# Another order of TensorE's products in the steps of a Mamba-style layer with a mixture of experts

**Trace summary.** How to read it: one execution, slowest core, us unless ns; L and a number is a source line. 1 busy time by engine, 2 the same in 40 slices (tenths; PEclk the granted TensorE clock), 3 DMA queues, 4 the chain that set the end, 5 groups by cost and what they waited for, 6 DMA issues and landing times.

```text
span 584.2 us, 10300 instructions; the slowest of 8 cores (582.9 to 584.2 us)
## 1 busy us (share of the span) xinstructions
PE 573.0 (98%) x3626; PEld 494.1 (85%) x3626; DVE 443.9 (76%) x696; ACT 477.6 (82%) x784; POOL 379.9 (65%) x264
## 2 busy tenths in 40 slices
PE   7999999999999999999999999999999999999996
PEld 7788788888888888888888888888888888888884
DVE  6978767788776967779676967679677887678976
ACT  4799798896889788896899868897988968899722
POOL 3337657787677657796577767776577876776621
PEclk9999999999999999999999999999999999999989
DMA  7787736565477645656655854558355654780000
GB/s 190 227 197 186 206 103 175 143 159 160 125 157 158 163 119 146 146 161 162 135 160 163 255 152 130 143 147 196 95 175 145 165 146 127 163 172 11 0 1 36
DMA packets 27730, 84.70 MB, mean 145 GB/s; under 512 B 3616, under 2 KB 4640, under 8 KB 27552
## 3 DMA queue, kind: packets, MB, share of 16 engines
q1 hardware_dynamic: 27680, 84.06, 55.5%
HBM read 83.26 MB, written 0.79 MB: 144 GB/s over the span
## 4 chain that ended last, share of the span: by engine, by line
PE 90%; ACT 3%; DVE 3%; POOL 1%; issue 1%; DMA 1%; POOLq 0%; DVEq 0%; ACTq 0%
PE pA L481 49%; PE pO L580 14%; PE pY L552 5%; PE pI L565 5%; PE pA L535 5%; PE pA L524 5%; PE pA L541 2%; PE pO L481 1%; PE pO L632 1%; DVE conv_b L1208 1%; PE pA L666 1%; ACT Wc L939 1%; PE pA L641 1%; DMA xin<-in_x 1%; PE pI L756 0%
## 5 line engine op out<-in xcount | busy, mean ns | idle before, releaser
L481 PE MATMUL pA<-xT,Wc 128*128 128x256 f32 (+2 forms) x1692 | 320.2, 342 | 0.9 <-DVE conv_b L1208 0.8
L481 PEld LDWEIGHTS pA<-xT,Wc 128*128 128x128 f32 x1692 | 261.6, 188 | 40.2 <-issue 5.1
L1642 POOL TENSOR_TENSOR Wc<-raw,Wc 128x1024 fp32r<-128x1024 f32 x70 | 167.6, 2400 | 142.6 <-ACT Wc L939 131.7
L1208 DVE SCALAR_TENSOR_TENSOR conv<-pA,par,conv 128x511 f32<-128x511 f32 x186 | 137.8, 747 | 9.6 <-ACT conv L883 5.1
L1180 DVE SCALAR_TENSOR_TENSOR Wo<-raw,par,Wo 128x512 fp32r<-128x512 f32 x64 | 62.1, 1007 | 60.2 <-ACT Wo L958 60.2
L580 PE MATMUL pO<-Wo,gT 128*128 128x512 f32 x360 | 91.3, 402 | 0.3 <-issue 0.3
L883 ACT ACTIVATE conv<-pA,par 128x512 f32<-128x512 f32 x62 | 48.1, 776 | 51.4 <-PE pA L481 51.3
L918 ACT ACTIVATE S<-S,neg 128x128 f32<-128x128 f32 x256 | 78.0, 389 | 0.0
L580 PEld LDWEIGHTS pO<-Wo,gT 128*128 128x128 f32 x360 | 65.7, 189 | 14.2 <-issue 0.5
L1236 DVE TENSOR_TENSOR S<-S,Gm 128x1024 f32<-128x1024 f32 x32 | 48.4, 1513 | 34.4 <-ACT S L924 34.3
L939 ACT ACTIVATE Wc<-raw 128x1024 fp32r<-128x1024 f32 x71 | 73.8, 1049 | 0.0
(11 more groups left out here) (197 smaller groups left out, 708.0 us busy)
## 6 DMA issues: line engine op xcount, KB each, us to landing
raw<-in_wc SPq DMA_DIRECT2D x71, 512.0 KB, 5.3
raw<-in_wo SPq DMA_DIRECT2D x32, 512.0 KB, 5.4
S<-scratch_cum SPq DMA_DIRECT2D x32, 512.0 KB, 6.5
ecb<-scratch_ec SPq DMA_DIRECT2D x64, 128.0 KB, 6.6
xin<-in_x SPq DMA_DIRECT2D x4, 256.0 KB, 4.0
base<-in_base SPq DMA_DIRECT2D x1, 1024.0 KB, 8.7
raw<-in_wc SPq DMA_DIRECT2D x2, 256.0 KB, 6.9
out<-acc SPq DMA_DIRECT2D x2, 256.0 KB, 2.0
```

What stands on the lines that cost most here:

```text
L481: mm = pe.matmul(dst, Wc[:, w % NW, wl, part, k, :], xT[:, xl, k, first:end], start=(m == 0), stop=(m == 3 * KT - 1))
L1208: ins = dve.scalar_tensor_tensor(out=dst[:, skip:], in0=bank_of[kind, q][:, halo + skip - s:halo + width - s], scalar=tap_of(kind, q, TAPS ...
L1642: pool.tensor_tensor(Wc[:, w % NW, 1, :, :, :].rearrange("p t k c -> p (t k c)"), raw[:, n % NRAW, :, :].rearrange("p t c -> p (t c)"), Wc ...
```

**Timings so far.**

| | before |
|---|---|
| median of 3 runs | 586.29 us |
| profiled execution | 586.18 us |
| its span, slowest core (cores 582.9 to 584.2) | 584.2 us |
| PE busy (matmuls) | 573.0 us, 98% |
| PEld busy (weight loads) | 494.1 us, 85% |
| DVE / ACT / POOL busy | 443.9 / 477.6 / 379.9 us |
| share of PE in the chain of waits | 90% |
| DMA, mean | 145 GB/s |

**Task.**

```python
proj = layernorm(x) @ in_proj_w.T                 # gate, x, B, C, dt
xBC = silu(conv4(xBC) + conv_b)                   # 4 taps along the sequence
scores = C @ B.T * exp(cum_i - cum_j) * mask * dt # per head, within a chunk
y_intra = scores @ x                              # products within
state = decay * state + (B * dt * fall).T @ x     # carried state
y_inter = (C * exp(cum)) @ state                  # products across
g = (y_intra + y_inter + D * x) * silu(gate)
out = rmsnorm_per_group(g) * norm_w @ out_w.T     # output
x = x + layernorm(out);  x = x + layernorm(ffn(layernorm(x)))   # 8 experts, top 2, LoRA
```

**Change tried.** For steps 2 to ND-3, TensorE's order becomes: turns, x, both halves of gate, carried state, products within, (b, c, scores where due), output, products across. Before it was: turns, x, carried state, first half of gate, within, second half of gate, across, (b, c, scores), output. ScalarE does the high half of the gated result and the lag of the next duo ahead of the copy of the carried state. VectorE does the fade one step later, behind the scaling of x. GpSimd does the low half of the gated result ahead of the low half of the next x weights. The ring of banks follows the new order.

```diff
+        def is_grouped(k):
+            return 2 <= k <= ND - 3
...
+            if is_grouped(k):
+                add_item(("g", k + 1))
             if is_duo(k):
                 add_item(("st", k))
...
-            if is_duo(k + 1) and k > 0:
+            if is_duo(k + 1) and k > 0 and not is_grouped(k):
                 add_item(("g", k + 1))
...
+                    if is_grouped(k):
+                        project_gate(k + 1, 0)
+                        project_gate(k + 1, 1)
                     if is_duo(k):
                         carry(k)
-                    if is_duo(k + 1) and k > 0:
+                    if is_duo(k + 1) and k > 0 and not is_grouped(k):
                         project_gate(k + 1, 0)
+                        project_gate(k + 1, 1)
                     if k == ND - 1:
                         output(k - 2, (1,))
                     if is_duo(k) and k < ND - 1:
                         within(k)
-                    if is_duo(k + 1) and k > 0:
-                        project_gate(k + 1, 1)
...
-                    if is_duo(k) and k < ND - 1:
+                    if is_duo(k) and k < ND - 1 and not is_grouped(k):
                         across(k)
...
                         output(k - 1)
+                    if is_grouped(k):
+                        across(k)
...
                     first_tap("x", 2 * k + 3)
+                    if is_grouped(k):
+                        hi(k - 1)
+                        lag(k + 1)
                     copy_prev(k)
-                    hi(k - 1)
+                    if not is_grouped(k):
+                        hi(k - 1)
                     square(k - 1)
...
-                    lag(k + 1)
+                    if not is_grouped(k):
+                        lag(k + 1)
...
                         scale_x(2 * k + 1)
+                    if is_grouped(k - 1):
+                        fade(k - 1)
...
-                    fade(k)
+                    if not is_grouped(k):
+                        fade(k)
...
                 scale_x(2 * k + 1)
+                fade(k - 1)
                 scores(k)
...
+                    if is_grouped(k):
+                        lo(k - 1)
                     if is_duo(k + 2) and k > 0:
                         lo_c(w_of("x", 2 * k + 4))
                     if is_duo(k - 1) and k < ND:
-                        if k > 1:
+                        if k > 1 and not is_grouped(k):
                             lo(k - 1)
```

**Outcome.** The kernel now needs 5.7% more time.

The changed kernel takes 620.18 us (median of 6 runs, 619.29 to 622.08), the one before 586.71 us in the same comparison: a ratio of 1.0573, 95% interval 1.056 to 1.0586. The forecast was 579.0 us. Some executions of any kernel here run with a lower granted clock on one die and take longer; every time and ratio in this document leaves them out.

A forecast was written before the change was run, and what follows sets the result against it. The prediction took TensorE, busy 98% of the span, to bound the kernel. Fewer switches between full-precision and split products were to save 0.28 us a step, about 8 us in all, giving 579.0 us, range 573.5 to 585.5.

The forecast's parts named there:

- two places where TensorE might come to wait: Output, about 0.9 us earlier, its gated low halves keeping an estimated 2 us; turn with scores, already waiting for silu of x.
- A removed wait or an earlier operand is therefore worth nothing: TensorE's loop, busy 98% without gaps mid-kernel: only the time of the same matmuls in another order was to count.
- The tight place: Turn of the step with scores, already waiting for ScalarE's silu of x: part of TensorE's gain taken back in 7 steps.
- The switches: TensorE's changes between full-precision and split products, four entries into each kind per step becoming two: estimated 0.28 us a step.
- The strongest way to a slower kernel: Later fade delays gate, high and low half; output waits about 0.5 us in each of 28 steps, ending at 592 us.

**Why the prediction was wrong.**

**The main cause: the scores ask for B and C too early.** The forecast said faster, and checked two places where TensorE might come to wait: the output and the turn. It left out the scores. In the 7 steps with scores TensorE stands 2.3 us waiting for the silus of B and C, 15.8 us by the view of waits. ScalarE does these silus behind the copy of the carried state. The change put gate ahead of the carried state and the products across behind the output, so 1.0 us is left between the end of the carried state and the scores where there had been 5.1 us, and copy, square, table load and the two silus need 3.2 us. Shown by two runs with one edit each: with the silus of B and C moved ahead of the copy the kernel took 593.7 us instead of 620.2, with only the scores moved behind the output 598.0 us. With the lag put back behind the silus instead it took 619.7 us: the diff's own move of the lag on ScalarE was not the cause. Of the 28.9 us that the 7 steps lost, 15.8 us are this wait, 9.9 us the slower work behind it and 4 us a wait for the bank of C (both below); the order gives about 1 us back.

**The clock made the wait dearer.** After the 2.3 us of idling, the granted clock fell in six of seven steps; in one step it was 0.62 on average over 4.4 us (levels 1.2 and 2.4 GHz), and the 12 matmuls of the output took up to 4.4 us from start to start instead of 2.9. Summed over the seven outputs and the scores and turns of B ahead of them, that is 9.9 us on the slowest core against their lengths without a wait (7.2 in the outputs alone). On cores 2 and 6, with the same waits, the clock fell in four of the seven steps and the spans were 614.0 and 614.5 us instead of 618.2. In the page "TensorE: Matmul & The Clock Gate" of the Trainium skill, section "HAM oscillation — how this bites in real kernels", each wait for data throws the array back to the slow clock, so that the work behind it starts cold; the waits there last about 3 to 5 us. The trace agrees, with the output at 4.41 us behind the wait and 2.9 us in the run without it, but here a wait of 2.3 us was enough, in 43 of 56 cases over the 8 cores.

**"A removed wait or an earlier operand is therefore worth nothing; only the time that the same matmuls take in another order counts."** True of the kernel before, and the wrong question for the change. A list without gaps says nothing of how far each operand is from being late. The forecast checked the output's operands (right: its gated low half is never what it waits for) and the turn, and left out the scores, whose slack by the trace before was 1.0 us (CT done at 279.49, scores at 280.51) with 4 us of TensorE's work about to leave from in front of them.

**The tight place was put at the turn of the step with scores, where part of the gain would be taken back.** The right step of the loop, the wrong operand, and far too small a size: I took "ScalarE's work there is only reordered" as if its end would stay, but one item of that list waits for the carried state, which TensorE moved by 3 us. Once the scores' wait was removed, the turn's wait did show, 0.3 us in 7 steps with the scores behind the output (2.1 us by the view of waits).

**Two smaller waits of the same kind.** The fade, done a step later, stood ahead of the taps of C on VectorE, and TensorE's second x product waits for that bank: the x and gate of those steps take 8.97 us instead of 8.31 in 6 steps, 4 us. The sum of a finished group stood on VectorE behind the advance of the carried state, and in the 6 steps with B and C behind the low halves of the output weights too; the output waits for the sum, about 0.6 us in these 6 steps and 1.3 us in step 29 (steps 0.8 and 1.2 us longer), 5.7 us in all. Of these seven steps only step 29 has an advance that waits for the copy of the carried state, 1.5 us. In the six with B and C the advance follows the taps of x at once; there TensorE asks for the sum about 1 us earlier, since the products across no longer stand ahead of the output. How much of that wait is due to the low halves was not tried apart. With the fade and the sum moved, and the scores behind the output, the kernel took 589.3 us against 598.0 with the scores moved alone. The rows of the changed kernel show a third engine in it:

```profile
274.05 2.43 POOL L1660 TENSOR_TENSOR Wc<-raw,Wc 128x1024 fp32r<-128x1024 f32 x1
274.07 3.63 DVE L1194 SCALAR_TENSOR_TENSOR Wo<-raw,par,Wo 128x512 fp32r<-128x512 f32 x2 [0.25 <-ACT Wo L967]
...
278.50 3.05 PE L585 MATMUL pO<-Wo,gT 128*128 128x512 f32 x12 [0.61 <-DVE acc L1339]
...
297.33 1.42 DVE L1194 SCALAR_TENSOR_TENSOR Wo<-raw,par,Wo 128x512 fp32r<-128x512 f32 x2 [2.50 <-ACT Wo L967]
```

The two low halves ahead of the sum took 3.63 us beside a GpSimd subtraction, and 1.42 us at 297.33 with GpSimd idle. The kernel before had a slow pair in the same kind of step, 2.97 us at 260.61, so this is not new with the change. By the page "SBUF — State Buffer" of the Trainium skill, section "SBUF: two separate sides", a VectorE operation with two inputs in SBUF and a GpSimd operation that reads SBUF need the same pair of ports, and the one that starts first blocks the other for all of its length; these rows agree, with GpSimd 0.02 us ahead.

**The switches: the gain was there, and I counted it one-sidedly.** The forecast took 0.28 us a step from returns between full-precision and split products. Measured from start to start, x and gate in a row take 8.31 us where the three pieces took 8.82 (5.60 + 1.70 + 1.52): 0.51 us, more than I had said. But the products within now follow the carried state directly, and its last part takes 0.53 us to the next start instead of 0.25; and the output with the products across and the turn takes 4.59 us instead of 4.49. Net 0.1 to 0.2 us a step, 2 us in the 14 steps with neither scores nor B and C. I priced the edges that go away and none of the new ones.

**The last step.** Gate was also put ahead of the products within in steps 1 and 30. In step 30 TensorE then has 1.0 us instead of 2.4 us from the end of the products within to the next turn, and the last step's products within wait 1.24 us (0.27 us ahead of its output before); the time from the last step to the end grew from 39.0 to 40.4 us. That the VectorE work between them (skip, scores, fade, scaling) is what takes the time is read from the timeline and was not tried.

**The range.** 573.5 to 585.5 us left out every kernel of this study that has the new order. With TensorE's new order kept and the waits for B, C and the sums removed it took 587.7 us, 1.0015 of the kernel before (1.0004 to 1.0026): the order as such is worth about nothing, since what it saves in plain steps goes to the turn in steps with scores and to the last step. The strongest way to a slower kernel was put at 592 us and through the output; the loss came through the scores, and with the clock on top.

**What to carry to other kernels.**

When an engine without gaps gets a new order, write for each operand the distance, before and after, between its producer's last input on that engine and its use; whatever sits between two of its own items (here carried state to scores, 5.1 to 1.0 us) is the slack of every engine that turns one into the other. Look at the rare steps first: 7 of 32 steps held 28.9 of 34 us. A wait of 2.3 us on TensorE cost 3.7 us here on the slowest core, with the clock (2.3 and 9.9 / 7), so price both; and when an edge between two kinds of matmuls is removed, look for the edge that is made.

**What the runs showed that I had not expected.**

One wait of 2.3 us in an otherwise full TensorE stream was enough for the granted clock to fall to 1.2 GHz for most of the 4.4 us behind it, in six of the seven such steps on the core shown; the seventh, at 282.27, with the same wait, kept its full clock (output 2.89 us). Over all 8 cores the clock fell in 43 of 56 such steps, and which steps kept it differs from core to core. The neighbours of a full-precision product matter: the last part of the carried state takes 0.25 us ahead of gate or output and 0.53 us ahead of the products within, whose weight loads stand idle for 0.33 us there:

```profile
363.91 0.85 PEld L557 LDWEIGHTS pY<-S,xs 128*64 128x64 f32 x16 [0.33 <-issue]
```
